# Two-layer graph kernel: the node table in two 4-byte parts, and 14 of 64 gather steps on TensorE

## The edit

The table is held as two parts of type float32r (4 bytes) instead of three of bf16, and the 0/1 matrices of nodes are written in float32r as well, in a tile of their own. TensorE picks 14 of 64 steps (7 groups) instead of 10 (5 groups); a group takes 40 matmuls instead of 60, of the same 480 columns. A table block lies feature by row instead of row by feature, so that the mask product writes contiguously. To make room, destination matrices come in batches of 8 steps instead of 16 (8 batches in a chunk), the edge buffer shares memory with another tile, so that the first edges are loaded only after layer 0, and the preparation of the source indices stands earlier.

```diff
-    B = 16
+    B = 8
+    BATCHES_OF = [(0, 1), (2, 3), (4,), (5,), (6,), (7,)]
-    SPLITS = 3
+    SPLITS = 2
-    PICKED = 10
+    PICKED = 14
-        hot_node = rows_flat[:, 0:HOT].bitcast(bf16).rearrange("p (s j g e) -> p s j g e", s=2, j=J, g=GROUP)
-        table = sb("table", [P, SPLITS, SPAN * D], bf16)
+        table = sb("table", [P, SPLITS, SPAN * D], fp32r)
+        node_wide = sb("node_wide", [P, 2, J, GROUP, P], fp32r)
...
-                            mm = pe.matmul(acc[side][:, g, :], hot_node[0:TP, side, j, g, :],
+                            mm = pe.matmul(acc[side][:, g, :], node_wide[0:TP, side, j, g, :],
                                            table[0:TP, part, j * W_ROW:(j + 1) * W_ROW],
...
                     pick_group(number, (slot + 1 + i) % 2, first=first and i < 2)
                     if counted and i > 0:
-                        count_batch(pair * (2 * BATCHES) + (slot * BATCHES + i - 1), (i - 1) % 2, B)
+                        for b in BATCHES_OF[i - 1]:
+                            count_batch(pair * (2 * BATCHES) + (slot * BATCHES + b), b % 2, B)
...
                 dve.tensor_tensor(
-                    hot_node[:, (slot + 1 + i) % 2, :, :, :],
+                    node_wide[:, (slot + 1 + i) % 2, :, :, :],
                     src_w.rearrange("p (g e) -> p g e", g=GROUP).unsqueeze(1).to_broadcast([P, J, GROUP, P]),
                     threshold[:, :, :].unsqueeze(2).to_broadcast([P, J, GROUP, P]), ALU.is_equal)\
                    .then_inc(node_hot, 1)
...
                 dve.tensor_tensor(
-                    picked.rearrange("p (g d r) -> p g r d", g=GROUP, d=D),
-                    acc[(slot + 1 + i) % 2].rearrange("p g (r d) -> p g r d", d=D),
-                    mask[:, i * GROUP:(i + 1) * GROUP, :].unsqueeze(3).to_broadcast([P, GROUP, R, D]),
+                    picked.rearrange("p (g d r) -> p g d r", g=GROUP, d=D),
+                    acc[(slot + 1 + i) % 2].rearrange("p g (d r) -> p g d r", d=D),
+                    mask[:, i * GROUP:(i + 1) * GROUP, :].unsqueeze(2).to_broadcast([P, GROUP, D, R]),
                     ALU.mult).then_inc(acc_free, 1)
...
                 for i in range(GROUPS):
                     pick_step(0, pair, slot, i)
-                    if i < BATCHES:
-                        hot_batch(pair * (2 * BATCHES) + (slot * BATCHES + i), i % 2, t0 + i * B, B)
+                    for b in BATCHES_OF[i] if i + 1 < GROUPS else ():
+                        hot_batch(pair * (2 * BATCHES) + (slot * BATCHES + b), b % 2, t0 + b * B, B)
```

More of the change, by code:

```diff
@@ L7, in gnn_resnorm @@
     fp32, bf16, i32, i16 = mybir.dt.float32, mybir.dt.bfloat16, mybir.dt.int32, mybir.dt.int16
+    fp32r = mybir.dt.float32r
     ALU, ACT, AX = mybir.AluOpType, mybir.ActivationFunctionType, mybir.AxisListType
@@ L95, in gnn_resnorm @@
         x_sb = sb("x_sb", [P, K, D], fp32)
-        a_sb = sb("a_sb", [P, K, D], fp32)
+        spread = sb("spread", [P, 2 * T * D], fp32)
+        a_sb = spread[:, 0:K * D].rearrange("p (k d) -> p k d", d=D)
+        edge = spread[:, :].rearrange("p (s n) -> p s n", s=2)
         rows_big = sb("rows_sb", [P, SPAN, D], fp32)
@@ L118, in gnn_resnorm @@
         gath = sb("gath", [P, 2, T * D], fp32)
-        edge = sb("edge", [P, 2, T * D], fp32)
         scan = sb("scan", [P, 2, T * D], fp32)
@@ L122, in gnn_resnorm @@
         src_flat = scan[:, 1, 0:STEPS]
-        src_nat = edge[:, 1, 0:STEPS].bitcast(i32)
-        src10 = edge[:, 0, STEPS + 3:STEPS + 3 + (STEPS + 1) // 2].bitcast(i16)[:, 0:STEPS]
-        keep = sb("keep", [P, STEPS], fp32)
+        src_nat = rows_flat[:, 0:STEPS].bitcast(i32)
+        src_floor = rows_flat[:, STEPS:2 * STEPS]
+        src10 = scan[:, 0, STEPS + 3:STEPS + 3 + (STEPS + 1) // 2].bitcast(i16)[:, 0:STEPS]
+        keep = sb("keep", [P, STEPS], bf16)
         dst_hi = sb("dst_hi", [P, STEPS], bf16)
         dst_lo = sb("dst_lo", [P, STEPS], bf16)
-        scratch = edge[:, 0, 0:STEPS]
+        hot_both = sb("hot_both", [P, 2 * B * (HI + P) // 2], fp32)
+        hot_lo = hot_both[:, 0:B * P].bitcast(bf16).rearrange("p (s b l) -> p s b l", s=2, b=B)
+        hot_hi = hot_both[:, B * P:B * (P + HI)].bitcast(bf16).rearrange("p (s b l) -> p s b l", s=2, b=B)
+        scratch = hot_both[:, 0:STEPS]
         scratch_i = scratch.bitcast(i32)
[L130 to L133, removed]
+        square = hot_both[:, 0:GMAX * D].rearrange("p (k d) -> p k d", d=D)
         ident = sb("ident", [P, P], fp32)
@@ L160, in gnn_resnorm @@
         fix = sb("fix", [P, D], fp32)
[L162 to L166, removed]
+        count, has_h = (diag[0:HI, h, :] for h in range(2))
+        total, end_f = (hot_both[0:HI, h * P:(h + 1) * P] for h in range(2))
+        end_i = lane_i[0:HI, :]
         ps_t = [pb(f"ps_t{i}", [P, BANK]) for i in range(2)]
@@ L291, in pe_chunk, with has_picked @@
             return pair * 2 + (layer * (LAST_PE - FIRST_PE + 1) + slot - FIRST_PE)
+        def has_picked(pair, slot):
+            if not isinstance(pair, int):
+                return True
+            return (pair, slot) == (PAIRS, 0) or FIRST_PE <= 2 * pair + slot < MAIN
         PIECES = T * D // BANK
@@ L313, in _ @@
             load_idx(0, 0, 0, 0, T)
+            sp.dma_start(src_flat.bitcast(i32), src_t).then_inc(src_loaded, 16)
+            sp.dma_start(src_nat, src).then_inc(src_loaded, 16)
             for h in range(2):
@@ L326, in _ @@
             sp.dma_start(dst_sb[:, :], dst).then_inc(dst_loaded, 16)
-            sp.dma_start(src_flat.bitcast(i32), src_t).then_inc(src_loaded, 16)
-            sp.dma_start(src_nat, src).then_inc(src_loaded, 16)
             load_idx(0, 0, 1, T, T)
@@ L356, in _ @@
             load_srcs(1, T)
-            sp.wait_ge(spread_kept, 3)
-            for slot in range(2):
-                load_edges(slot, slot * T)
             with sp.Fori(1, PAIRS) as pair:
@@ L394, in _ @@
             load_table(1)
+            for slot in range(2):
+                load_edges(slot, slot * T)
             with sp.Fori(1, PAIRS) as pair:
@@ L450, in table_parts @@
                             act.wait_ge(rest_made, 2 * (SPLITS - 1) * layer + 2 * (part - 1) + h + 1)
-                        act.activation(table[0:TP, part, a:b], table_in[:, a:b], ACT.Copy).then_inc(part_made, 1)
+                        act.activation(
+                            table[0:TP, part, a:b].rearrange("p (j d q) -> p j d q", d=D, q=R),
+                            table_in[:, a:b].rearrange("p (j q d) -> p j d q", d=D, q=R), ACT.Copy,
+                        ).then_inc(part_made, 1)
             def store(layer, pair, slot, t0, n):
@@ L670, in _ @@
             for b, n in enumerate(TAIL_BATCHES):
-                if b + 1 < GROUPS:
-                    pick_group(number + b + 1, b % 2)
+                if b % 2 == 0 and b // 2 + 1 < GROUPS:
+                    pick_group(number + b // 2 + 1, (b // 2) % 2)
                 count_batch(MAIN * BATCHES + b, b % 2, n, last=b == len(TAIL_BATCHES) - 1)
@@ L695, in _ @@
             dve.memset(x_sb[96:P, NLAST:K, :], 0.0).then_inc(x_pad, 1)
+            dve.wait_ge(src_loaded, 32)
+            dve.tensor_scalar(src_flat, src_flat.bitcast(i32), 0.1, -0.45, ALU.mult, ALU.add).then_inc(src10_made, 1)
+            dve.tensor_scalar(src_floor, src_nat, 0.1, -0.45, ALU.mult, ALU.add).then_inc(src10_made, 1)
+            dve.wait_ge(src10_made, 1)
+            dve.tensor_scalar(src_flat, src_flat, ROUND, None, ALU.add).then_inc(src10_made, 1)
+            dve.wait_ge(src10_made, 2)
+            dve.tensor_scalar(src_floor, src_floor, ROUND, None, ALU.add).then_inc(src10_made, 1)
+            dve.wait_ge(src10_made, 3)
+            dve.tensor_scalar(src10, src_flat, ROUND, None, ALU.subtract).then_inc(src10_made, 1)
+            dve.wait_ge(src10_made, 4)
+            dve.tensor_scalar(src_floor, src_floor, ROUND, -float(R), ALU.subtract, ALU.mult).then_inc(src10_made, 1)
+            dve.wait_ge(const_made, 13)
+            dve.tensor_copy(part_first_f[:, :], part_first[:, :]).then_inc(src10_made, 1)
+            dve.wait_ge(src10_made, 6)
+            dve.tensor_tensor(src_q[:, :], src_nat, src_floor, ALU.add).then_inc(src10_made, 1)
+            dve.wait_ge(src10_made, 7)
+            for j in range(J):
+                ins = dve.tensor_scalar(threshold[:, j, :], zero_b[:, :], part_first_f[:, 0:1], float(j),
+                                        ALU.add, ALU.add)
+            ins.then_inc(src10_made, 1)
+            dve.wait_ge(src10_made, 8)
             dve.wait_ge(w_loaded, 64)
@@ L716, in _ @@
                     ins.then_inc(ca_kept, 2 if steps else 1)
[L719 to L737, removed]
             dve.wait_ge(dst_loaded, 16)
@@ L744, in _ @@
             dve.tensor_scalar(keep[:, 1:STEPS], keep[:, 1:STEPS], 2.0, -1.0, ALU.mult, ALU.add).then_inc(prep, 2)
-            dve.wait_ge(src10_made, 8)
             dve.tensor_scalar(scratch_i, dst_sb[:, :], 7, None, ALU.logical_shift_right).then_inc(prep, 1)
```

(10 more changed lines are left out.)

## The computation

```python
# layer 0
phi_all = h @ phi_w.T + phi_b
e = (h[dst] - h[src]) @ theta_w.T + theta_b + phi_all[src]
x = layernorm(h + segment_max(e, dst))
# layer 1
m = relu(x[src] + edge_attr_48)
x = layernorm(x + (1 + eps) * x + segment_sum(m, dst))
```

## Baseline

| | before |
|---|---|
| median time | 3886.96 us |
| the profiled execution: its own time, its span | 3887.39 us, 3885.6 us |
| GpSimd busy (POOL) | 2919.4 us (75%) |
| TensorE matmul busy (PE) | 3134.9 us (81%) |
| VectorE busy (DVE) | 2421.6 us (62%) |
| mean of the mask product (L877), 240 of them | 1857 ns |
| mean of the sum over ten (L884) | 1153 ns |
| mean of the copy of the indices (L858) | 284 ns |
| mean of the 0/1 matrix of nodes (L861) | 1491 ns |

### Profiler output for the unedited kernel

How to read it: one execution, slowest core, us unless ns; L and a number is a source line. 1 busy time by engine, 2 the same in 40 slices (tenths; PEclk the granted TensorE clock), 3 DMA queues, 4 the chain that set the end, 5 groups by cost and what they waited for, 6 DMA issues and landing times.

```text
span 3885.6 us, 43134 instructions
## 1 busy us (share of the span) xinstructions
PE 3134.9 (81%) x16282; PEld 1560.6 (40%) x16282; DVE 2421.6 (62%) x4228; ACT 214.8 (6%) x238; POOL 2919.4 (75%) x3059
## 2 busy tenths in 40 slices
PE   3799999999999999960027999999999999999600
PEld 3445555555444444530013444444444444444300
DVE  4787878787877777771426565555656555565624
ACT  1000000000000000000011010100101010010100
POOL 7777777777777777776777777777777777777767
PEclk7899999999999999985568999999999999999855
DMA  4221212121212212111113222232322223231221
GB/s 128 71 60 40 60 40 59 40 60 40 60 40 49 50 40 60 40 46 43 41 47 93 57 70 78 56 92 56 92 56 64 84 56 92 56 91 40 62 55 41
DMA packets 128947, 233.07 MB, mean 60 GB/s; under 512 B 60464, under 2 KB 110353, under 8 KB 118927
## 3 DMA queue, kind: packets, MB, share of 16 engines
q0 software_dynamic: 97344, 74.95, 12.6%
q10 hardware_dynamic: 8128, 82.24, 5.7%
q1 hardware_dynamic: 23432, 75.33, 5.5%
HBM read 142.88 MB, written 89.43 MB: 60 GB/s over the span
## 4 chain that ended last, share of the span: by engine, by line
POOL 40%; issue 13%; DMA 0%; DVE 0%; POOLq 0%; ACT 0%; DVEq 0%
POOL gath L508 35%; POOL rows_sb L575 5%; DMA rows_sb<-scan_rows,end_sb 0%; DMA scan_rows<-fix,fix_i 0%; DMA gath<-x_rows,idx 0%; DMA fix<-scan_rows,fix_i 0%; DVE scan L828 0%; DMA scan_rows<-scan 0%; DMA x_rows<-x_sb 0%; POOLq L84 0%; POOLq L553 0%; POOL fix L563 0%; DVE rows_sb L960 0%; DVE var L963 0%; DVE mean L958 0%
## 5 line engine op out<-in xcount | busy, mean ns | idle before, releaser
L649 PE MATMUL ps_c<-table,rows_sb 125*128 125x480 bf16 x14400 | 3004.8, 372 | 357.1 <-issue 189.2
L649 PEld LDWEIGHTS ps_c<-table,rows_sb 125*128 125x128 bf16 x14400 | 1420.7, 99 | 1901.3 <-issue 289.7
L508 POOL DMA_INDIRECT gath<-x_rows,idx x1421 | 1346.6, 948 | 442.2 <-issue 432.7
L508 POOL DMA_INDIRECT gath<-c_rows,idx x1379 | 1318.5, 956 | 420.2 <-issue 420.2
L877 DVE TENSOR_TENSOR rows_sb<-ps_c,mask 128x960 f32<-128x960 f32 x240 | 445.7, 1857 | 943.9 <-PE ps_c L649 938.0
L834 DVE TENSOR_TENSOR_SCAN scan<-ps_t,scan,gath 128x64 f32<-128x64 f32 (+1 forms) x2496 | 603.5, 324 | 118.6 <-ACT gath L476 78.3
L861 DVE TENSOR_TENSOR rows_sb<-ps_t,threshold 128x2560 bf16<-128x2560 int16 x240 | 357.9, 1491 | 8.3
L884 DVE TENSOR_REDUCE gath<-rows_sb 128x96 f32<-128x960 f32 x240 | 276.7, 1153 | 8.3
L575 POOL DMA_INDIRECT rows_sb<-scan_rows,end_sb x196 | 208.6, 1064 | 62.0 <-issue 59.1
L785 DVE TENSOR_TENSOR hot_lo<-ps_t,dst_lo 128x2048 bf16<-128x2048 f32 x104 | 236.6, 2275 | 0.0
L788 DVE TENSOR_TENSOR hot_hi<-ps_t,dst_hi 128x1568 bf16<-128x1568 f32 x104 | 184.8, 1777 | 0.0
(11 more groups left out here) (110 smaller groups left out, 402.3 us busy)
## 6 DMA issues: line engine op xcount, KB each, us to landing
scan_rows<-scan ACTq DMA_DIRECT2D x50, 1536.0 KB, 6.5
edge<-edge_attr SPq DMA_DIRECT2D x24, 1536.0 KB
gath<-x_rows,idx POOLq DMA_INDIRECT x1421
gath<-c_rows,idx POOLq DMA_INDIRECT x1379
srcs<-src_tenth SPq DMA_DIRECT2D x48, 320.0 KB
rows_sb<-scan_rows,end_sb POOLq DMA_INDIRECT x196, 2.4
rows_sb<-c_rows SPq DMA_DIRECT2D x1, 2343.8 KB
rows_sb<-x_rows SPq DMA_DIRECT2D x1, 2343.8 KB
```

Source lines behind the costliest of these rows:

```text
L508: pool.indirect_dma_start(gath[:, slot, t * D:(t + 1) * D], None, table, bass.IndirectOffsetOnAxis(ap=idx[:, slot, t:t + 1], axis=0),).the ...
L649: mm = pe.matmul(acc[side][:, g, :], hot_node[0:TP, side, j, g, :], table[0:TP, part, j * W_ROW:(j + 1) * W_ROW], start=(j, part) == (0, 0 ...
```

## Expected

The prediction took the VectorE-TensorE loop, no longer GpSimd's gathers, to bound the changed kernel: 3887 + 132 (layer 1) + 127 (layer 0) - 54 (given back) = 4092 us, range 3985 to 4215.

## Measured

Run time went up by 9.1%.

The change made the kernel slower: 4243.61 us (median of 4 runs, 4240.31 to 4246.63) against 3887.39 us in runs beside them, a ratio of 1.0915 (95% interval 1.0896 to 1.0934). The forecast was 4092 us with a range to 4215: the direction was right, the loss was 356 us where 205 was expected.

A forecast was written before the change was run, and what follows sets the result against it.

The forecast's parts named there:

- the float32r matmul put at the bf16 pace: TensorE's picked groups: a float32r matmul was assumed to keep 0.2025 us, so a group takes 8.1 us.
- layer 0 of the kernel before put at 67.2 us a chunk throughout: Layer 0 before the change: GpSimd's pace, 54 gathers of 1.245 us each, 67.2 us a chunk.
- 54 us given back outside the chunks: Savings: 14 us from earlier preparation and one table part less, 40 us from tails whose gathers are no longer late.
- GpSimd would no longer decide, the loop would: Chunks: GpSimd falls to 50 gathers, 62.3 us; layer 1's loop of VectorE and TensorE takes 73.8 us.
- The step of VectorE: VectorE's work per step: 4.7 us becomes 5.3, seven times instead of five; matrix write 2.8 us, mask product about 1.2.
- a slower float32r matmul: Risk in TensorE's groups: a float32r matmul slower than bf16 would cost far more than forecast; no size given.
- The slow restart of TensorE after its gap: TensorE's first group after VectorE's adding and scanning runs at a lower clock; 3.5 us in layer 1's loop.
- four batches in the first two steps, counted before the third group: Layer 0: destination batches, 2.05 us each, delay TensorE; chunk 71 us, 73 with slow restart; 24 chunks lose about 127 us.
- layer 1 was said to go at the loop's 68.2 us: Layer 1 before the change: the loop between VectorE and TensorE sets 68.2 us a chunk, 63.81 plus 4.43 idle.

## Afterwards

### Why the forecast had the direction and missed the size

What failed are terms of the sum and not its mechanism: the float32r matmul put at the bf16 pace (0.2025 us; it took 0.2167), layer 0 of the kernel before put at 67.2 us a chunk throughout (66.2 on average), and 54 us given back outside the chunks (about 20).

The main cause of the 9.15%: moving four more steps of each chunk to TensorE put two more groups of 40 matmuls, 2 x 8.67 = 17.3 us, into a loop in which VectorE and TensorE wait for each other, and took only 4 x 1.245 = 5.0 us of gathers from GpSimd. The loop, 58.4 us a chunk in layer 0 with five groups and the rest of the change, became 75.1 us in both layers, against the 67.2 us of 54 gathers that had set the end. Three runs show it. With ten picked steps and all else of the change the kernel took 3887.42 us against 3887.29 before: the rest of the change, 4-byte tables and matrices included, costs nothing there. With 12 picked steps it took 3862.99 us, 0.6% less than before: the loop then takes 66 to 68 us and GpSimd's 52 gathers 64.7. With 14 picked steps in bf16 it took 3995.41 us: still slower than before, without any 4-byte element.

Point by point:

- **GpSimd would no longer decide, the loop would.** Right. After the change GpSimd waited 608 us for index loads that follow VectorE's scans; before it waited for none.
- **The step of VectorE: 2.8 us for the 4-byte matrix, 1.2 us for the contiguous mask product, 5.3 us in all.** Right: 2.82, 1.16 and 5.3 us. The Trainium skill, "VectorE: DVE Perf Modes", section "Mode 2×_1P — pack two bf16 into one 32-bit read", requires a 16-bit dtype for two results a cycle; the trace agrees, 1.49 us for the 2,560 bf16 results and 2.82 us for the same number in 4 bytes.
- **A float32r matmul was assumed to keep the bf16 pace of 0.2025 us.** This is the mis-sized term. It measured 0.2167 us, so a group took 8.67 us instead of 8.1, and five groups a chunk over 48 chunks make 137 us. The weight load went from 98 to 192 ns at the same time; with bf16 elements in the same loop the group was back at 8.1 us. The forecast named a slower float32r matmul as a risk, but gave it no price. That the longer load is what stretches the matmul is likely and was not isolated. On the load alone the Trainium skill, "TensorE: Matmul & The Clock Gate", section "Weight-path perf modes — Fast Weight Load (FWL) and DoubleRow", says that the fast load is on for 128 weights unless the input is FP32; the loads of this trace agree with that if float32r counts as FP32.
- **The slow restart of TensorE after its gap, taken as 3.5 us in layer 1.** Too large for the change: the first group took 10.37 us at a granted clock of 0.85, 1.7 us over the steady 8.67. That hid about 43 us of the miss (24 x 1.8).
- **Layer 0: four batches in the first two steps, counted before the third group.** The mechanism was right: with the batches dealt out 1, 1, 1, 1, 2, 2 the kernel took 4215.40 us, 28 us less. The chunk was put at 71 to 73 us and measured 75.1, again by the matmul's 0.0142 us (40 x 5 x 0.0142 = 2.8 us).
- **Layer 0 of the kernel before, put at 67.2 us a chunk.** GpSimd's gathers went at that pace, but VectorE, late to the first chunk, was still catching up: until about 1045 us its scans mostly lay 65.0 us apart and waited for no gather, and the figure was read from 1000 us on. The 23 chunks took 66.2 us on average, which is 24 us of the miss.
- **54 us given back: 14 by earlier preparation and one table part less, 40 in tails in which gathers are no longer late.** Wrong in size. All that lies outside the chunks gave back 19.8 us. Layer 0's tail gave 15.9, where the waits for gathers fell from 35.4 to 19.3 us and did not vanish; layer 1's tail gave 2.6 (its waits for gathers went from 17.3 to 13.6 us), the start 2.9 and the last layer norm 2.0; the last picked chunk of layer 0 took 1.7 us more, and the stretch between the layers 1.9.
- **Before, layer 1 was said to go at the loop's 68.2 us.** True of its chunks, but GpSimd set the end there too: with ten picked steps and a loop about 10 us shorter (an estimate, 2 x 5.3 + 3 x 8.67 + 1.7 + 19.3 = 57.6 us) the time did not move, and VectorE waited 27.5 us for the next gathers instead of 8.7.

The ledger, by the starts of the scans in the two profiled executions, whose spans differ by 353 us: layer 0's 23 chunks lost 205.5 us (127 were forecast for 24), layer 1's 24 chunks 167.3 (132), and the rest gave back 19.8 (54). Of the 356 us, the element type is worth 248 at 14 picks, 101 of them by the matrix writes and 147, by difference, mostly by the matmul; at 10 picks, where GpSimd's gathers wait for nothing, the 4-byte kernel took as long as the one before.

What stays open: why the restart of TensorE differs from chunk to chunk (below), and what exactly stretches the matmul.

### What to carry to other kernels

When work moves from one engine to another, compare two whole loops, the one that loses the work and the one that gains it, and look for the count at which they cross: here 10 steps were bound by gathers, 14 by the loop, and 12 were 0.6% faster than the kernel before. Read the pace of a stage over the whole stage: in the kernel before, the nine chunks of layer 0 at 67.4 us hid twelve at 65.0. The price of an element type or of a slower write depends on whether its engine's chain sets the pace: here it was nothing at 10 steps, and at 14 steps it was paid, for the matrix writes, by about the two of seven that lie on that chain. An assumed rate that enters a sum 200 times a chunk deserves a range of its own.

### What the runs showed of the hardware

- A float32r matmul of 480 columns took 0.2167 us, a bf16 one 0.2025 us, both at a granted clock of 1.00; the weight loads took 192 and 98 ns.
- Writing 960 results from PSUM into contiguous places took 1.16 us, with a stride of 40 bytes 1.86 us. The mask was read in another order too, so the stride by itself was not isolated.
- The restart after a gap did not follow the length of the gap. The first group lost 3.1 us after 4.4 us of idle (kernel before), 1.7 us after 12.8 us (the change) and 3.2 us after 10.1 us (with half of each 0/1 matrix left out), at granted clocks of 0.81, 0.85 and 0.73 over the group. With 12 picks, three gaps of 12.7 us were followed by first groups of 11.7, 10.4 and 11.2 us, at granted clocks of 0.70, 0.85 and 0.75 in their first 10 us.
